# A graph-attention layer on eight cores: the set-up reordered, its weight splitting moved from GpSimd to VectorE, and the own x loaded through ScalarE's queue

### What is the reference?

```python
Wh = h @ W                                     # h is 8192 x 256
e = leaky_relu(Wh @ a_src + (Wh @ a_dst).T, 0.2)
attn = softmax(where(adj > 0, e, -9e15), axis=1)
h_attn = attn @ Wh                             # 8192 x 8192 times 8192 x 256
h_enh = silu(ln(Wh @ fe1_w + fe1_b)) @ fe2_w + fe2_b
B, C, dt = split(Wh @ W_bcdt + b_bcdt, 3, axis=1)       # 128 columns each
ab = softmax(dt + A, axis=1) * B @ abp_w + abp_b
h_part, z = split((Wh * ab) @ W_hz + b_hz, 2, axis=1)   # 512 columns each
hs = (h_part * silu(z) + h_part * D) @ out_w + out_b
hs = hs * (1 + C @ cp_w + cp_b)
g = sigmoid(silu(ln(concat(h_attn, hs) @ g1_w + g1_b)) @ g2_w + g2_b)
fused = g * h_attn + (1 - g) * hs + h_enh
out = ln(x + ln(fused))
```

### Which lines change?

The low parts of `W_bcdt` (two of its three column blocks, now one step each) and of `W_hz` are made by VectorE instead of GpSimd, and their high parts are split into the same steps. The four transfers of the own transposed x are issued by ScalarE, ahead of its other work; SyncE issues `W_bcdt` and `W_hz` one place earlier. The projection runs over the first half of the contraction for both groups and then over the second half, with 2 and 3 idle matmuls on the identity (`fill`) in between. The steps of TensorE, ScalarE and VectorE stand in a new order, PSUM banks follow it, and in the loop's opening the two last state steps stand ahead of the second `g_low`. The steps `wh_high`, `wh_copy`, `wh_low`, `h0`, `h0_low` and `h0_high` now take one block each, with the same instructions; these rewrites are left out here.

```diff
-HIGH_AT = {"W": 1, "W_bcdt": 3, "W_hz": 4}
-LOW_AT = {"W": ("low_v", 2), "W_bcdt": ("low_p", 1), "W_hz": ("low_p", 3)}
-
-
-JOBS = [("wh", 0), ("wd", 0), ("wh", 1), ("wc", 0), ("dt", 0), ("b", 0), ("dt_turn", 0), ("dt", 1), ("b", 1), ("s", 0), ("dt_turn", 1), ("a_turn", 0), ("c", 0),
-        ("abp", 0), ("s", 1), ("a_turn", 1), ("c", 1), ("abp", 1), ("hz0", 0), ("hz1", 0), ("hz2", 0), ("hz3", 0),
+HALVES = {"W": 1, "dt": 3, "b": 4, "W_hz": 5}
+
+
+JOBS = [("wh", 0), ("wh", 1), ("wd", 0), ("dt", 0), ("wc", 0), ("b", 0), ("dt_turn", 0), ("dt", 1), ("b", 1), ("s", 0), ("dt_turn", 1), ("c", 0), ("a_turn", 0),
+        ("s", 1), ("abp", 0), ("a_turn", 1), ("c", 1), ("abp", 1), ("hz0", 0), ("hz1", 0), ("hz2", 0), ("hz3", 0),
         ("hz0", 1), ("hz1", 1), ("hz2", 1), ("hz3", 1), ("out", 0), ("max", 0), ("ext", 0), ("out", 1)]
...
-        def xt(g, ks=range(FK)):
-            for k in ks:
-                sp.dma_start(xt_raw[:, g, k], d["xt_own"][k, :, g * COLS:(g + 1) * COLS]).then_inc(sem[f"in_xt{g * FK + k}"], 16)
-
         def scan(c):
             sp.dma_start(x_sb[:, c % X_SLOTS], d["x_chunks"][:, c * SCAN:(c + 1) * SCAN, :]).then_inc(sem[f"in_x{c % X_SLOTS}"], 16)
 
         for k in range(FK):
             sp.dma_start(raw["W"][:, k], d["W"][k * P:(k + 1) * P, :]).then_inc(sem[f"in_W{k}"], 16)
-            xt(0, (k,))
         sp.dma_start(col[:, :], d["columns"]).then_inc(sem["in_col"], 16)
         sp.dma_start(wt_sb[:, :, :], d["wt"].rearrange("(k p) c -> p k c", p=P)).then_inc(sem["in_wt"], 16)
-        xt(1)
+        weight("W_bcdt")
         sp.dma_start(wct[:, :], d["wct"]).then_inc(sem["in_wct"], 16)
-        weight("W_bcdt")
         sp.dma_start(abp_w[:, :], d["abp_w"]).then_inc(sem["in_abp_w"], 16)
         scan(0)
+        weight("W_hz")
         scan(1)
-        weight("W_hz")
         scan(2)
         scan(3)
...
-        def low(n, cols=slice(None)):
-            pool.wait_ge(sem["weight_hi"], HIGH_AT[n])
-            return nc.gpsimd.tensor_tensor(lo[n][:, :, cols], raw[n][:, :, cols], hi[n][:, :, cols].bitcast(F32), ALU.subtract)
-
...
-        low("W_bcdt", slice(2 * S, 3 * S))
-        low("W_bcdt", slice(0, S)).then_inc(sem["low_p"], 1)
-        for k in range(FK):
-            pool.wait_ge(sem["weight_hi"], HIGH_AT["W_hz"] + k)
-            nc.gpsimd.tensor_tensor(lo["W_hz"][:, k], raw["W_hz"][:, k], hi["W_hz"][:, k].bitcast(F32), ALU.subtract).then_inc(sem["low_p"], 1)
         keep["x_pad"]()
...
-            for _ in range(WARM):
+            fill(WARM)
+
+        def fill(times):
+
+            for _ in range(times):
                 nc.tensor.matmul(ps[:, BANKS - 1, 0:P], ident[:, :], ident[:, :], start=True, stop=True)
 
-        def project(g):
+        def project(g, k):
+            at = k * GROUPS + g + 1
+            pe.wait_ge(sem["weight_hi"], HALVES["W"] + k)
+            pe.wait_ge(sem["xt_hi"], at)
             for b in range(FK):
-                out, cols = bank(pe, "wh", g, b, "wh_lo", g * FK + b + 1), slice(b * P, (b + 1) * P)
-                for k in range(FK):
-                    at = g * FK + k + 1
-                    pe.wait_ge(sem["weight_hi"], HIGH_AT["W"] + k)
-                    pe.wait_ge(sem["xt_hi"], at)
-                    nc.tensor.matmul(out, hi["W"][:, k, cols], xt_hi[:, g, k], start=(k == 0), stop=False)
-                    pe.wait_ge(sem["low_v"], k + 1)
-                    nc.tensor.matmul(out, lo["W"][:, k, cols], xt_hi[:, g, k], start=False, stop=False)
-                    pe.wait_ge(sem["xt_lo"], at)
-                    last = nc.tensor.matmul(out, hi["W"][:, k, cols], xt_lo[:, g, k], start=False, stop=(k == FK - 1))
-                last.then_inc(sem["wh_mm"], 1)
-
-        def from_wh(g, out, n, cols):
-            weight(pe, n)
+                if k == 0:
+                    bank(pe, "wh", g, b, "wh_lo", g * FK + b + 1)
+                out, cols = made("wh", g, b), slice(b * P, (b + 1) * P)
+                nc.tensor.matmul(out, hi["W"][:, k, cols], xt_hi[:, g, k], start=(k == 0), stop=False)
+                pe.wait_ge(sem["weight_lo"], HALVES["W"] + k)
+                nc.tensor.matmul(out, lo["W"][:, k, cols], xt_hi[:, g, k], start=False, stop=False)
+                pe.wait_ge(sem["xt_lo"], at)
+                last = nc.tensor.matmul(out, hi["W"][:, k, cols], xt_lo[:, g, k], start=False, stop=(k == FK - 1))
+                if k == FK - 1:
+                    last.then_inc(sem["wh_mm"], 1)
+
+        def from_wh(g, out, part, cols):
+            pe.wait_ge(sem["weight_lo"], HALVES[part])
 
             def parts(k):
                 pe.wait_ge(sem["wh_hi"], g * FK + k + 1)
                 pe.wait_ge(sem["wh_lo"], g * FK + k + 1)
+            return product(nc, out, hi["W_bcdt"], lo["W_bcdt"], lambda k: wh_hi[:, g, k], lambda k: wh_lo[:, g, k], FK, cols, parts)
...
-        warm_up(), project(0), wd_row(), project(1), constants(), dt(0), b_part(0), dt_turn(0), dt(1), b_part(1), s_row(0), dt_turn(1), a_turn(0), c_row(0)
-        abp(0), s_row(1), a_turn(1), c_row(1), abp(1), hz(0, 0), hz(0, 1), hz(0, 2), hz(0, 3)
-        hz(1, 0), hz(1, 1), hz(1, 2), hz(1, 3), out_part(0, 1), turn_extremes(), out_part(0, 2), spread_extremes(), out_part(0, 4), out_part(1, 4)
+        warm_up(), project(0, 0), fill(2), project(1, 0), fill(3), project(0, 1), project(1, 1), wd_row()
+        dt(0), constants(), b_part(0), dt_turn(0), dt(1), b_part(1), s_row(0), dt_turn(1), c_row(0), a_turn(0), s_row(1), abp(0), a_turn(1), c_row(1), abp(1)
+        hz(0, 0), hz(0, 1), hz(0, 2), hz(0, 3), hz(1, 0), hz(1, 1), hz(1, 2), hz(1, 3)
+        out_part(0, 2), turn_extremes(), out_part(0, 3), spread_extremes(), out_part(0, 4), out_part(1, 4)
 
...
+        def load_xt(g, k):
+            act.dma_start(xt_raw[:, g, k], d["xt_own"][k, :, g * COLS:(g + 1) * COLS]).then_inc(sem[f"in_xt{g * FK + k}"], 16)
+
+        def high_W(k):
+            act.wait_ge(sem[f"in_W{k}"], 16)
+            nc.scalar.copy(hi["W"][:, k], raw["W"][:, k]).then_inc(sem["weight_hi"], 1)
+
+        def high_bcdt(at):
+            act.wait_ge(sem["in_W_bcdt"], 16)
+            nc.scalar.copy(hi["W_bcdt"][:, :, at:at + S], raw["W_bcdt"][:, :, at:at + S]).then_inc(sem["weight_hi"], 1)
+
+        def high_hz(k):
+            act.wait_ge(sem["in_W_hz"], 16)
+            nc.scalar.copy(hi["W_hz"][:, k], raw["W_hz"][:, k]).then_inc(sem["weight_hi"], 1)
+
+        def xt_high(g, k):
+            act.wait_ge(sem[f"in_xt{g * FK + k}"], 16)
+            nc.scalar.copy(xt_hi[:, g, k], xt_raw[:, g, k]).then_inc(sem["xt_hi"], 1)
+
...
-        high_part("W", 0), xt_high(0, (0,)), high_part("W", 1), xt_high(0, (1,)), s_high(), xt_high(1), wh_parts(0), wd_copy(), high("W_bcdt"), wh_parts(1)
-        c_high(), dt_copy(0), b_copy(0), softmax(0), dt_copy(1), b_copy(1), softmax(1), high_part("W_hz", 0), s_copy(0), high_part("W_hz", 1)
-        c_copy(0), h0_high(0), s_copy(1), c_copy(1), h0_high(1)
-        z_silu(0, 0), add_D(0, 0), z_silu(0, 1), add_D(0, 1), z_silu(0, 2), add_D(0, 2), z_silu(0, 3), add_D(0, 3)
+        load_xt(0, 0), load_xt(1, 0), load_xt(0, 1), load_xt(1, 1)
+        high_W(0), xt_high(0, 0), xt_high(1, 0), high_W(1), xt_high(0, 1), xt_high(1, 1), s_high(), wh_high(0, 0), wh_copy(0, 0), wh_high(0, 1), wh_copy(0, 1)
+        wh_high(1, 0), wh_copy(1, 0), high_bcdt(2 * S), wh_high(1, 1), wh_copy(1, 1), high_bcdt(0), dt_copy(0), c_high(), wd_copy(), softmax(0), dt_copy(1)
+        b_copy(0), high_hz(0), high_hz(1), s_copy(0), softmax(1), b_copy(1), c_copy(0), h0_high(0, 0), h0_high(0, 1), s_copy(1), h0_high(1, 0)
+        z_silu(0, 0), h0_high(1, 1), add_D(0, 0), c_copy(1), z_silu(0, 1), add_D(0, 1), z_silu(0, 2), add_D(0, 2), z_silu(0, 3), add_D(0, 3)
...
+        def low_bcdt(part, at):
+            low(lo["W_bcdt"][:, :, at:at + S], raw["W_bcdt"][:, :, at:at + S], hi["W_bcdt"][:, :, at:at + S], "weight_hi", HALVES[part], "weight_lo")
+
+        def low_hz(k):
+            low(lo["W_hz"][:, k], raw["W_hz"][:, k], hi["W_hz"][:, k], "weight_hi", HALVES["W_hz"] + k, "weight_lo")
 
...
-        low_W(0), xt_low(0, (0,)), low_W(1), xt_low(0, (1,)), dt_bias(), s_weights(), xt_low(1), wh_low(0), wh_low(1), scores(0), c_weights(), scores(1), maximum(0), scores(2)
-        shares(0), maximum(1), ab(0), shares(1), h0(0), h0_low(0), ab(1), h0(1), h0_low(1), scores(3)
-        scores(4), scores(5), u_product(0, 0), scores(6), u_product(0, 1), scores(7), scores(8), u_product(0, 2), scores(9), scores(10), u_product(0, 3)
-        scores(11), scores(12), u_product(1, 0), scores(13), scores(14), u_product(1, 1), scores(15)
+        low_W(0), xt_low(0, 0), xt_low(1, 0), low_W(1), xt_low(0, 1), xt_low(1, 1), dt_bias(), s_weights(), wh_low(0, 0), wh_low(0, 1), wh_low(1, 0)
+        low_bcdt("dt", 2 * S), wh_low(1, 1), low_bcdt("b", 0), scores(0), c_weights(), maximum(0), scores(1), shares(0), maximum(1), low_hz(0), ab(0)
```

(55 more changed lines are left out.)

### Where does the old version spend its time?

The page is one execution under the profiler, slowest core; times in us unless marked ns, Lnnn a source line. Parts: engine busy times, 40 slices in busy tenths (PEclk is TensorE's granted clock), DMA queues, the critical chain, the costliest instruction groups (busy, mean ns, idle before and its releaser), DMA issues.

```text
span 346.1 us, 6392 instructions; the slowest of 8 cores (342.7 to 346.1 us)
## 1 busy us (share of the span) xinstructions
PE 327.8 (95%) x2275; PEld 299.8 (87%) x2275; DVE 300.1 (87%) x550; ACT 226.5 (65%) x410; POOL 24.0 (7%) x36
## 2 busy tenths in 40 slices
PE   5998899999999999999999999999999999999970
PEld 4785588549999999999999999999998888998960
DVE  1486699879999999999988999999957869898986
ACT  3667355465766877787777777877844357959741
POOL 0105000000000000000000000000000130411112
PEclk9699699999999999999999999999999999999995
DMA  6996079985899999999899999996200000000001
GB/s 152 343 339 218 1 216 289 314 282 196 254 242 299 319 293 321 313 318 313 233 315 329 325 319 319 326 313 216 63 4 1 2 2 0 2 0 31 2 30 61
DMA packets 24065, 68.48 MB, mean 198 GB/s; under 512 B 2016, under 2 KB 15072, under 8 KB 18912
## 3 DMA queue, kind: packets, MB, share of 16 engines
q1 hardware_dynamic: 24032, 68.06, 62.5%
HBM read 67.00 MB, written 1.05 MB: 197 GB/s over the span
## 4 chain that ended last, share of the span: by engine, by line
PE 87%; DVE 5%; issue 3%; DMA 2%; ACT 1%; POOL 0%; SPq 0%; DVEq 0%; POOLq 0%
PE ps L782 18%; PE ps L778 17%; PE ps L779 17%; PE ps L1101 3%; PE ps L1100 3%; PE ps L1102 3%; PE ps L130 3%; PE ps L131 3%; PE ps L132 2%; PE ps L1124 2%; PE ps L1123 2%; PE ps L1125 2%; PE ps L1112 2%; DMA early_xt_raw<-xt_own 2%; DVE early_junk L563 2%
## 5 line engine op out<-in xcount | busy, mean ns | idle before, releaser
L778 PE MATMUL ps<-ring_g_hi,ring_w_hi 128*128 128x258 f32 x504 | 124.1, 283 | 0.1
L779 PE MATMUL ps<-ring_g_lo,ring_w_hi 128*128 128x258 f32 x504 | 123.6, 282 | 0.0
L778 PEld LDWEIGHTS ps<-ring_g_hi,ring_w_hi 128*128 128x128 f32 x504 | 95.2, 189 | 0.7 <-DVE hs L599 0.3
L779 PEld LDWEIGHTS ps<-ring_g_lo,ring_w_hi 128*128 128x128 f32 x504 | 95.4, 189 | 0.2 <-issue 0.2
L820 ACT ACTIVATE ring_w_hi<-ring_m 128x1024 fp32r<-128x1024 f32 x64 | 67.7, 1058 | 42.1 <-PE ps L782 26.5
L885 DVE SCALAR_TENSOR_TENSOR ring_m<-he,q_all,ring_adj 128x1024 f32<-128x1024 f32 x64 | 82.3, 1286 | 0.0
L891 DVE SCALAR_TENSOR_TENSOR ring_w_lo<-ring_m,ring_w_hi 128x1024 fp32r<-128x1024 f32 x64 | 78.5, 1226 | 3.9 <-ACT ring_w_hi L820 3.7
L782 PE MATMUL ps<-ring_g_hi,ring_w_lo 128*128 128x258 f32 x504 | 70.8, 283 | 0.0
L782 PEld LDWEIGHTS ps<-ring_g_hi,ring_w_lo 128*128 128x128 f32 x504 | 65.0, 189 | 0.0
L806 ACT ACTIVATE ring_x_in<-ring_x_in,f_all 128x256 f32<-128x256 f32 x64 | 32.0, 500 | 4.7 <-DMA ring_x_in<-x_chunks 4.7
L897 DVE TENSOR_TENSOR ring_g_lo<-ring_x_in,ring_g_hi 128x516 fp32r<-128x516 f32 x32 | 22.3, 696 | 1.0 <-ACT ring_g_hi L814 1.0
(11 more groups left out here) (199 smaller groups left out, 553.8 us busy)
## 6 DMA issues: line engine op xcount, KB each, us to landing
ring_adj<-adj_chunks SPq DMA_DIRECT2D x32, 1024.0 KB, 11.7
early_x_sb<-x_chunks SPq DMA_DIRECT2D x8, 1024.0 KB, 10.1
ring_x_in<-x_chunks SPq DMA_DIRECT2D x32, 256.0 KB, 10.8
ring_xt_slot<-xt_slices SPq DMA_DIRECT2D x16, 512.0 KB, 12.5
early_xt_raw<-xt_own SPq DMA_DIRECT2D x4, 256.0 KB, 6.5
long_W_hz_raw<-W_hz SPq DMA_DIRECT2D x1, 1024.0 KB, 14.4
late_g_w_raw<-g_w SPq DMA_DIRECT2D x1, 1024.0 KB, 13.7
late_fe_w_raw<-fe_w SPq DMA_DIRECT2D x2, 512.0 KB, 10.4
```

Of the source, the lines that this page charges most:

```text
L778: nc.tensor.matmul(ps[:, s, 0:FE], w, g_hi[:, c % GC, k], start=begin, stop=False)
L779: nc.tensor.matmul(ps[:, s, 0:FE], w, g_lo[:, c % GC, k], start=False, stop=False)
```

### How fast was the old version?

| | |
|---|---|
| median of 3 runs | 346.16 us (345.89 to 348.48) |
| profiled execution | 348.27 us, span of its slowest core 346.1 us (cores: 342.7 to 346.1) |
| busy share of the span | TensorE 95%, VectorE 87%, ScalarE 65%, GpSimd 7% |
| granted TensorE clock, 8 to 16 us | 0.57 |
| granted TensorE clock, 32 to 40 us | 0.71 |
| granted TensorE clock, 50 us to 120 us | 1.00 |
| VectorE busy, 0 to 40 us | 20.6 us |
| VectorE busy, 40 to 60 us | 19.9 us |
| a 128 x 1024 subtraction on VectorE (low part of a weight tile in the loop) | 1226 ns |
| one score product on VectorE | about 0.35 us from one to the next |

### Faster or slower?

The edit saved 1.3% of the run time.

The changed kernel takes 343.76 us (median of 12 runs, 341.82 to 345.38), against 348.31 us for the kernel before in the same session. The ratio is 0.9874, with a 95% interval of 0.9851 to 0.9897: 1.3% faster, 4.4 us of 348.3. The prediction, 339.4 us with 336.5 to 343.0, had the direction right and 2.4 us too much gain; about 2.2 of the 4.4 us by which the absolute time was missed come from the kernel before, which measured 346.16 us in its first three runs and measures 348.31 us over twelve. Some executions, of any kernel here, run with one die at a lower clock and are left out of the ratios and comparisons (one of the twelve of before, 378.51 us, moves its median only from 348.25 to 348.31 us).

What follows compares the result with a forecast made beforehand. The prediction took TensorE's unbroken run into the full main loop as the bound, so set-up savings come off the end: 2.5 + 6.3 - 1.0 - 1.0 = 6.8 us off 346.2, giving 339.4 us, range 336.5 to 343.0.

Steps and rivals of the forecast that it cites:

- TensorE's unbroken run: TensorE work without gaps from 36.19 us to the loop's first matmul at 76.97 us; set-up time saved ahead shortens the total.
- The wait of 3.1 us ahead of the second abp product: TensorE's wait in the set-up, behind VectorE's low parts of h0; putting ab first should save up to 3.1 us.
- a VectorE that, full of score products, no longer keeps up: Up to the extremes, VectorE's score products keep it from following an earlier hz stage; 1.0 us given back.
- The clock term of 3.2 us: Half clock behind the wait: second abp product 2.0 us and first six hz matmuls 1.2 us, to be regained.
- VectorE's added work: VectorE takes over four low parts, about 3.3 us; part falls in idle time, so 1.0 us is charged.
- The opening, 2.5 us forecast: Ahead of the first dt product: x issued on ScalarE's queue and ahead of wt and columns brings it about 2.5 us forward.
- the other half of the forecast: In the loading, bytes of wt and columns no longer ahead of x; with ScalarE's queue, about 2.5 us together.

### Why the prediction had the direction right and the gain too large

**The main cause.** The loop starts when two things have been done one after the other: VectorE's score products, which yield the extremes of all scores, and the TensorE work that is queued behind those extremes. The change shortened both. The loop starts 4.63 us earlier (mean of eight cores, 74.65 to 70.01 us). Of these, 1.00 us comes ahead of the first dt product (TensorE's first product of Wh with `W_bcdt`), and 3.63 us from there to the loop. In the three cores of before whose clock did not fall on this stretch it took 56.95 us, and it takes 54.23 us after the change: 1.72 us less because one more pair of output products runs while TensorE waits for the extremes, and about 1.0 us less because VectorE reaches its run of score products earlier. The remaining 0.9 us is the mean over all eight cores of stretches at 1.2 GHz that no longer occur. The kernel before with only two exchanges of order (VectorE's ab product, softmax times B, ahead of the low parts of h0 = Wh * ab, and two more output products of TensorE ahead of the extremes) measured 0.9898 of its time (0.9857 to 0.9939), against 0.9874 (0.9851 to 0.9897) for the whole change in another session, and its stretch fell to 53.1 us in all eight cores, below the changed kernel's.

**That a microsecond taken ahead of TensorE's unbroken run comes off the end: this is the step that failed.** The prediction took that run for the bound since it saw no gap in core 3, the slowest core. In six of the other seven cores of the same trace TensorE waits 0.7 to 1.2 us for the extremes, and in core 3 itself the chain of waits goes through VectorE from 55.15 us to the extremes, which release TensorE at 64.67 us. With one output pair put back behind the extremes, TensorE does the same work, waits 2.87 us instead of 1.15, and the stretch grows from 54.2 to 55.9 us at full clock. A run without gaps in one core was no proof that another engine was not a microsecond behind it.

**The wait of 3.1 us ahead of the second abp product (the product with `abp_w`): cause right, worth less.** That it stood in VectorE's order was right: with the ab product alone moved forward, it fell from 3.1 to 0.00 us in every core. But the stretch shrank by 2.1 us, 1.0 us less than the wait, and the wait at the extremes grew from 1.2 to 1.95 us. The changed kernel keeps only 1.0 us of it: its last low part of h0 ends 21.1 us behind the first dt product, against 20.0 us with that single exchange and 22.1 us before. Four score products (1.4 us) now stand between the two halves of group 1's h0, which is the likely reason; it was not run alone. The prediction had charged 1.0 us for a VectorE that, full of score products, no longer keeps up. That names the right bound, in one term and at half its size: 2.1 of the 3.1 us were given back.

**The clock term of 3.2 us was mis-sized.** It was priced from core 3, where the second abp product took 3.75 us (2.0 us more than the first) and the six matmuls behind it 1.2 us more than at full clock. Five of the eight cores ran through it at full clock or nearly so (1.95 us); the stretch holds 0 to 1.8 us of lost clock, 0.9 us on average. Even in core 3 it was not worth its full size: TensorE reached the extremes about 2.9 us later than at full clock and VectorE 1.8 us later, so the slow matmuls used up the 1.2 us of waiting that other cores show there, and the stretch grew by 1.8 us. That is also why this core showed no gap. As the prediction assumed, no fall was left on the stretch: 1.00 in all eight cores after the change. The Trainium skill ("TensorE: Matmul & The Clock Gate", section "HAM oscillation — how this bites in real kernels") tells of kernels in which waits between short groups of matmuls return the array to 1.2 GHz again and again. The traces agree in kind, with falls to 0.50 behind waits of 1.95 to 3.1 us in some cores, and none behind the same wait in other cores of the same execution.

**VectorE's added work, charged with 1.0 us, held TensorE up nowhere behind the first dt product.** Between that product and the extremes TensorE has no wait in any core of the changed kernel, though VectorE now makes 3.3 us of low parts. With the low parts given back to GpSimd the stretch grew by 0.70 us: a VectorE instruction beside GpSimd's subtraction took 2.28 us instead of 0.69 us, so in this order GpSimd's help was a loss. Whether VectorE, without both the low parts and GpSimd beside it, could have done the four score products named above earlier is not shown. The Trainium skill ("GPSIMD Engine Reference", section 1, Specifications) says that GpSimd's SBUF interface is shared with VectorE and contended by VectorE instructions with two SBUF inputs. The trace agrees: the stretched instructions have both inputs in SBUF (two h0 low parts took 3.40 us beside GpSimd and 1.28 us without it), while two h0 steps with one input in PSUM take 1.41 us beside GpSimd and 1.40 us without it.

**The opening, 2.5 us forecast, gave 1.0 us on average, and not through ScalarE's queue.** With the four transfers of x issued by SyncE in order of use, the last x piece was converted by 10.2 us in every core, against 10.4 to 13.0 us, and the kernel took 341.9 to 343.0 us. Without the idle matmuls the median first dt product moved by 0.14 us. The size itself is loose: the mean first dt product lies at 16.1, 16.8 and 17.9 us in the three traced executions with the opening of before, and at 15.6 to 16.2 us in the four with the new one and ScalarE's queue. What is left as its cause is x ahead of `columns` and `wt` (the other half of the forecast), the projection by halves of the contraction with the finer splitting, and the constants' products, which now stand behind the first dt product. None of them was run alone, so how they share the gain is not shown.

**The term that was missing.** The prediction has no term for the order of the output products. It was the largest single piece at full clock, 1.72 us.

The sum that the runs support, as means of eight cores: 1.0 (opening) + 1.0 (VectorE earlier) + 1.7 (output pair) + 0.9 (clock) = 4.6 us, less 0.35 us given back in the loop, 4.3 us; the timed ratio gives 4.4 us. That the two agree so closely is partly luck: the time is that of the slowest core, and the slowest cores of the two profiled executions differ by 5.3 us (346.1 to 340.8 us).

### What carries over to other kernels?

When one engine seems to run without a gap up to the point that matters, look at the same place in the other cores before calling it the bound, and ask what it has queued behind the last value that another engine delivers: work moved ahead of that value is free as long as the wait is there. Read what a lost clock costs in every core and not from the one with the most of it, and ask whether a wait further on absorbs a part. Before an order is changed along with placement and loading, try the exchange of two steps alone; here two exchanges carried 1.0% where everything together carried 1.3%.

### What did the runs show of the hardware that was not expected?

The set-up between the first dt product and the loop repeats to 0.02 us over eight cores as long as the clock stays up (54.22 to 54.24 us). Most of the spread between cores of the changed kernel came ahead of it (first dt product at 14.76 to 17.13 us); the loop and the rest behind it add 269.3 to 270.0 us. With the same wait of 2.86 to 2.88 us in all eight cores, two kept a granted clock of 1.00 and six showed 0.50 within the next microseconds; with a wait of 1.13 to 1.17 us at that place no core of four kernels showed less than 1.00.
